# One load for the own half of x, weighed products in PSUM, and a last norm from centred products

**Profiler page.** The page is one execution under the profiler, slowest core; times in us unless marked ns, Lnnn a source line. Parts: engine busy times, 40 slices in busy tenths (PEclk is TensorE's granted clock), DMA queues, the critical chain, the costliest instruction groups (busy, mean ns, idle before and its releaser), DMA issues.

```text
span 62.0 us, 970 instructions; the slowest of 8 cores (58.3 to 62.0 us)
## 1 busy us (share of the span) xinstructions
PE 51.0 (82%) x305; PEld 40.3 (65%) x305; DVE 36.5 (59%) x103; ACT 30.4 (49%) x63; POOL 30.6 (49%) x52
## 2 busy tenths in 40 slices
PE   4993099999979999798899899959999996999000
PEld 1330043778868999697798799949855785798000
DVE  0002003327879934993493769989569999944930
ACT  0633011402799666896446716649857083440230
POOL 6300003999998960049949960442734349500710
PEclk9999955558999999999999999999999999999999
DMA  0687999871000000000000000000000000000022
GB/s 0 135 126 195 311 340 361 302 261 62 0 0 0 0 0 0 0 11 0 0 0 0 0 5 0 11 5 0 0 0 0 5 0 0 0 0 0 0 85 85
DMA packets 1733, 3.56 MB, mean 58 GB/s; under 512 B 192, under 2 KB 1216, under 8 KB 1600
## 3 DMA queue, kind: packets, MB, share of 16 engines
q1 hardware_dynamic: 1296, 3.15, 16.3%
q10 hardware_dynamic: 432, 0.36, 2.8%
HBM read 3.24 MB, written 0.26 MB: 57 GB/s over the span
## 4 chain that ended last, share of the span: by engine, by line
PE 43%; DVE 18%; ACT 12%; DMA 11%; issue 8%; POOL 2%; POOLq 1%; SPq 1%; DVEq 0%
DMA xT_sb<-xt 11%; PE ps L370 5%; ACT h_hi L689 5%; PE ps L454 5%; PE ps L457 4%; PE ps L455 4%; DVE pT_lo L815 4%; DVE h L931 3%; PE ps L403 2%; PE ps L561 2%; ACT x L657 2%; ACT h L642 2%; DVE ps L834 2%; PE ps L417 2%; PE ps L421 2%
## 5 line engine op out<-in xcount | busy, mean ns | idle before, releaser
L454 PE MATMUL ps<-x1T_hi,up_hi 128*128 128x256 f32 (+1 forms) x30 | 9.4, 314 | 0.7 <-issue 0.7
L457 PE MATMUL ps<-x1T_lo,up_hi 128*128 128x256 f32 (+1 forms) x30 | 9.0, 299 | 0.0
L455 PE MATMUL ps<-x1T_hi,up_lo 128*128 128x256 f32 (+1 forms) x30 | 8.9, 296 | 0.0
L797 DVE SCALAR_TENSOR_TENSOR fT_lo<-ps,wb_sb,fT_hi 128x256 fp32r<-128x256 f32 (+1 forms) x3 | 1.7, 573 | 10.9 <-ACT fT_hi L638 10.9
L677 ACT ACTIVATE sg<-ps 128x256 f32<-128x256 f32 (+1 forms) x14 | 5.8, 411 | 4.4 <-PE ps L457 3.7
L642 ACT ACTIVATE h<-scored,nmax 128x1024 f32<-128x1024 f32 x4 | 4.6, 1157 | 4.8 <-DVE nmax L808 4.8
L283 POOL TENSOR_TENSOR up_lo<-up_raw,up_hi 128x256 fp32r<-128x256 f32 (+1 forms) x9 | 6.3, 704 | 0.7
L454 PEld LDWEIGHTS ps<-x1T_hi,up_hi 128*128 128x128 f32 x30 | 5.7, 189 | 1.1 <-issue 1.1
L370 PE MATMUL ps<-xT_sb,wb_sb 128*128 128x256 f32 (+1 forms) x6 | 4.0, 762 | 2.7 <-DMA xT_sb<-xt 2.7
L314 POOL TENSOR_TENSOR h_lo<-h,h_hi 128x512 fp32r<-128x512 f32 x3 | 4.3, 1434 | 3.8 <-ACT h_hi L689 3.8
L925 DVE TENSOR_TENSOR h<-sg,ps 128x256 f32<-128x256 f32 (+1 forms) x11 | 5.0, 459 | 1.6 <-ACT sg L677 1.5
(11 more groups left out here) (134 smaller groups left out, 128.8 us busy)
## 6 DMA issues: line engine op xcount, KB each, us to landing
up_raw<-up SPq DMA_DIRECT2D x1, 1088.0 KB, 11.2
dn_raw<-dn SPq DMA_DIRECT2D x1, 576.0 KB, 12.2
xn_sb<-xn SPq DMA_DIRECT2D x1, 512.0 KB, 8.2
xT_sb<-xt SPq DMA_DIRECT2D x2, 128.0 KB, 5.0
xT_sb<-xt SPq DMA_DIRECT2D x1, 256.0 KB, 7.4
out<-res SPq DMA_DIRECT2D x2, 128.0 KB, 1.7
const_sb<-const ACTq DMA_DIRECT2D x1, 160.0 KB, 7.5
sel_raw<-sel SPq DMA_DIRECT2D x1, 128.0 KB, 11.8
```

Of the source, the lines that this page charges most:

```text
L454: pe.matmul(dst, up_hi[:, u, :], x1T_hi[:, a:e], start=True, stop=False)
L455: pe.matmul(dst, up_lo[:, u, :], x1T_hi[:, a:e], start=False, stop=False)
L457: return pe.matmul(dst, up_hi[:, u, :], x1T_lo[:, a:e], start=False, stop=True)
```

**Starting point.**

| what | before |
|---|---|
| time, median of 3 runs | 63.31 us (63.03 to 63.96) |
| profiled execution: its time, span of the slowest core | 63.77 us, 62.0 us |
| spans of cores 0 to 7 | 58.3, 61.1, 59.7, 61.0, 58.7, 62.0, 58.6, 60.5 us |
| busy on core 5: TensorE, VectorE, ScalarE, GpSimd | 51.0, 36.5, 30.4, 30.6 us |
| granted TensorE clock, 40 slices of 1.55 us, tenths | 9999955558999999999999999999999999999999 |
| landing after issue: x quarters, x other half, constants, band | 5.0, 7.4, 7.5, 6.8 us |
| landing after issue: xn, up, dn | 8.2, 11.2, 12.2 us |

**Computes.**

```python
# x: (4, 1024, 128); E = 16 experts, TOP_K = 2, I = 64
f = x @ W + b
e = einsum('bsd,btd->bst', f, f) + clip(|s - t|, 0, 10) * 0.01
x = layernorm(x + softmax(e) @ f)
router = sigmoid(x @ gate_w + gate_b)
values, indices = top_k(router, 2);  values /= sum(values)
hg, hu = x @ experts_wg, x @ experts_wu            # every expert
all_out = (silu(hg) * hu) @ experts_wd
moe = sum(values * all_out[indices])
shared = (silu(x @ shared_wg) * (x @ shared_wu)) @ shared_wd
out = layernorm(x + shared + moe)                  # (x - mean) / sqrt(var + eps)
```

**Modification.**

- The own half of x comes as one load instead of two. Band and constants move from ScalarE's queue to SyncE's, behind all of x. One more warm-up matmul is run.
- The weighed `h` of pairs 2, 3 and 5 is written back into the PSUM bank of its spread gates instead of SBUF; VectorE splits those three (before: 1, 3 and 5), GpSimd 0, 1 and 4 (before: 0, 2 and 4). The banks of the spread gates change to fit.
- The down products run in a new order, high parts ahead of earlier pairs' low parts.
- The down weights of pairs 6 and 7 are centred (their row mean is subtracted) by ScalarE, and the transposed sum is turned with the identity less 1/128 instead of the identity, so that each row of the result has mean zero. The last norm then needs mean squares alone: VectorE's statistics for one block of a half, a square with accumulation on ScalarE for the other, and no shift.

```diff
-    N_WARM = 9
+    N_WARM = 10
-        W_BANK = (4, 5, 6, 7, 0, 1, 4, 5)
+        W_BANK = (4, 5, 6, 7, 0, 4, 1, 5)
-        DVE_LO = (1, 3, 5)
+        DVE_LO = (2, 3, 5)
+        def weighed(q):
+            return bank(W_BANK[q]) if q in DVE_LO else h[:, q, :]
...
-            sp.dma_start(xT[:, 0:HALF], xt_d[:, 0:HALF]).then_inc(x_in0, 16)
-            sp.dma_start(xT[:, HALF:OWN], xt_d[:, HALF:OWN]).then_inc(x_in1, 16)
+            sp.dma_start(xT[:, 0:OWN], xt_d[:, 0:OWN]).then_inc(x_in, 16)
             sp.dma_start(xT[:, OWN:], xt_d[:, OWN:]).then_inc(x_in2, 16)
+            sp.dma_start(bias[:, T_BAND:T_BAND + N_BAND], band_d).then_inc(band_in, 16)
+            sp.dma_start(const[:], const_d).then_inc(const_in, 16)
             sp.dma_start(xn[:], xn_d).then_inc(xn_in, 16)
...
             act.dma_start(wb[:], wb_d).then_inc(wb_in, 16)
-            act.dma_start(bias[:, T_BAND:T_BAND + N_BAND], band_d).then_inc(band_in, 16)
-            act.dma_start(const[:], const_d).then_inc(const_in, 16)
...
                 if part == 0:
                     pe.wait_ge(wb_in, 16)
-                    pe.wait_ge(x_in0, 16)
-                if part == 1:
-                    pe.wait_ge(x_in1, 16)
+                    pe.wait_ge(x_in, 16)
...
+                pool.tensor_scalar(centre[:], ident, -1.0 / P, None, ALU.add).then_inc(const_ok, 1)
...
-            h_low(2)
+            h_low(1)
...
                 for t in range(half * HT, (half + 1) * HT):
-                    pe.matmul(bank(Y_BANK[t], 0, P), h[:, q, t * P:(t + 1) * P], dn_raw[:, q, :], start=q == N_SPLIT,
-                              stop=False)
-            def transpose_y(half):
+                    last = pe.matmul(bank(Y_BANK[t], 0, P), h[:, q, t * P:(t + 1) * P], dn_c[:, q - N_SPLIT, :],
+                                     start=q == N_SPLIT, stop=q == QN - 1)
+            def turn_y(half):
                 pe.wait_ge(yT_ok, half + 1)
+                pe.wait_ge(const_ok, 4)
                 for t in range(half * HT, (half + 1) * HT):
-                    pe.matmul(bank(Y_BANK[t], 0, P), yT[:, t * P:(t + 1) * P], ident, is_transpose=True, start=False,
-                              stop=True).then_inc(y_ps, 1)
+                    pe.matmul(bank(Y_BANK[t], 0, P), yT[:, t * P:(t + 1) * P], centre[:], start=False, stop=False)
...
-            down(0)
-            down(1)
-            down(2)
-            down(3)
-            down(4)
-            last_split_down(5)
+            down_high(0)
+            down_high(1)
+            down_low(0)
+            down_high(2)
+            down_high(3)
+            down_low(2)
+            down_low(1)
+            down_high(4)
+            down_low(3)
+            down_high(5)
+            down_low(4)
+            down_low(5)
             whole_down(6, 0)
             whole_down(6, 1)
+            turn_y(0)
             whole_down(7, 0)
-            transpose_y(0)
+            turn_y(1)
             whole_down(7, 1)
-            transpose_y(1)
...
+            def square_y(half):
+                t = half * HT + 1
+                act.wait_ge(y_ps, t + 1)
+                act.activation(y_sq[:, half, :], bank(Y_BANK[t], 0, P), ACT.Square, scale=P ** -0.5,
+                               accum_out=squares[:, half, 2:3]).then_inc(square_ok, 1)
+            def centre_dn(n):
+                act.wait_ge(dn_in, 16)
+                act.activation(dn_sum[:], dn_raw[:, N_SPLIT + n, :], ACT.Copy, scale=-1.0 / P,
+                               accum_out=dn_mean[:, n:n + 1]).then_inc(dn_mean_ok, 1)
+                act.wait_ge(dn_mean_ok, n + 1)
+                act.activation(dn_c[:, n, :], dn_raw[:, N_SPLIT + n, :], ACT.Identity,
+                               bias=dn_mean[:, n:n + 1]).then_inc(dn_c_ok, 1)
...
             x1_high(0)
+            centre_dn(0)
...
             silu(5)
+            centre_dn(1)
             silu_logits()
...
             keep_y(1)
+            square_y(0)
+            square_y(1)
...
-                dve.tensor_tensor(h[:, q, :], h[:, q, :], bank(W_BANK[q]), ALU.mult).then_inc(h_ok, 1)
+                dve.tensor_tensor(weighed(q), h[:, q, :], bank(W_BANK[q]), ALU.mult).then_inc(h_ok, 1)
...
+            def mean_squares(half):
+                t = half * HT
+                dve.wait_ge(y_ps, t + 1)
+                dve.bn_stats(stats2[:, half, :], bank(Y_BANK[t], 0, P)).then_inc(stats2_ok, 1)
+                dve.wait_ge(stats2_ok, half + 1)
+                dve.bn_aggr(squares[:, half, 0:2], stats2[:, half, :]).then_inc(aggr2_ok, 1)
+                dve.wait_ge(aggr2_ok, half + 1)
+                dve.wait_ge(square_ok, half + 1)
+                dve.tensor_scalar(var_eps2[:, t:t + HT], squares[:, half, 1:3], EPS, None, ALU.add).then_inc(eps2_ok, 1)
...
-            h_low(1)
             weigh(2)
             weigh(3)
+            h_low(2)
             weigh(4)
+            weigh(5)
             h_low(3)
-            weigh(5)
             weigh(6)
             h_low(5)
             weigh(7)
```

More of the change, by code:

```diff
@@ L37, in build @@
     U_SLOTS = 2
-    N_WARM = 9
+    N_WARM = 10
+    N_SPLIT = 6
     assert OWN == BANK and 2 * I == P and 2 * E == 32 and HT == 2 and NB == 2 and QN == 2 * GROUPS
@@ L85, in build @@
         minus_half = sb("minus_half", [P, HT])
+        centre = sb("centre", [P, P])
+        dn_mean = sb("dn_mean", [P, QN - N_SPLIT])
+        dn_c = sb("dn_c", [P, QN - N_SPLIT, P])
         fT_hi, fT_lo = sb("fT_hi", [P, S], F32R), sb("fT_lo", [P, S], F32R)
@@ L122, in build @@
         yT = sb("yT", [P, OWN])
-        stats2, mean_var2 = sb("stats2", [P, QT, 6]), sb("mean_var2", [P, QT, 2])
-        var_eps2, rstd2, shift2 = sb("var_eps2", [P, QT]), sb("rstd2", [P, QT]), sb("shift2", [P, QT])
+        y_sq, dn_sum = sb("y_sq", [P, 2, P]), sb("dn_sum", [P, P])
+        stats2, squares = sb("stats2", [P, 2, 6]), sb("squares", [P, 2, 3])
+        var_eps2, rstd2 = sb("var_eps2", [P, QT]), sb("rstd2", [P, QT])
         res = sb("res", [P, QT, P])
@@ L144, in build @@
         D_BANK = (2, 3)
-        W_BANK = (4, 5, 6, 7, 0, 1, 4, 5)
+        W_BANK = (4, 5, 6, 7, 0, 4, 1, 5)
         Y_BANK = (6, 7, 0, 1)
-        N_SPLIT = 6
         PIECES = []
@@ L179, in dve_lo @@
             return sum(p in DVE_LO for p in range(q + 1))
-        wb_in, x_in0, x_in1, x_in2, band_in, const_in, xn_in, up_in, dn_in, sel_in, out_done = (sem(n) for n in (
-            "wb_in", "x_in0", "x_in1", "x_in2", "band_in", "const_in", "xn_in", "up_in", "dn_in", "sel_in", "out_done"))
+        wb_in, x_in, x_in2, band_in, const_in, xn_in, up_in, dn_in, sel_in, out_done = (sem(n) for n in (
+            "wb_in", "x_in", "x_in2", "band_in", "const_in", "xn_in", "up_in", "dn_in", "sel_in", "out_done"))
         (pool_step, const_ok, up_ok, dn_hi_ok, dn_lo_ok, half_ok, rstd_ok, h_lo_ok, fill_ok, rstd2_ok, zero_ok, x_lo_ok,
@@ L193, in build @@
         (f_hi_ok, x_hi_ok, p_ok, pT_hi_ok, oT_act_ok, x1_ok, x1T_hi_ok, silu_z_ok, gT_ok, sg_ok, h_hi_ok, sg_sh_ok,
-         hs_hi_ok, sel_ok, yT_ok, res_act_ok, u_ok) = (sem(n) for n in (
+         hs_hi_ok, sel_ok, yT_ok, res_act_ok, u_ok, dn_mean_ok, dn_c_ok, square_ok) = (sem(n) for n in (
             "f_hi_ok", "x_hi_ok", "p_ok", "pT_hi_ok", "oT_act_ok", "x1_ok", "x1T_hi_ok", "silu_z_ok", "gT_ok", "sg_ok",
-            "h_hi_ok", "sg_sh_ok", "hs_hi_ok", "sel_ok", "yT_ok", "res_act_ok", "u_ok"))
+            "h_hi_ok", "sg_sh_ok", "hs_hi_ok", "sel_ok", "yT_ok", "res_act_ok", "u_ok", "dn_mean_ok", "dn_c_ok", "square_ok"))
         (f_lo_ok, max_ok, pT_lo_ok, rz_ok, oT_ok, y_ok, stats_ok, aggr_ok, eps_ok, shift_ok, x1T_lo_ok, zb_ok,
@@ L200, in build @@
          picked_ok, gate_ok, g_hi_ok, g_ok, su_ok, h_ok, h_dve_lo_ok, hf_sh_ok, stats2_ok, aggr2_ok, hs_lo_ok,
-         eps2_ok, shift2_ok, res_ok) = (sem(n) for n in (
+         eps2_ok, res_ok) = (sem(n) for n in (
             "f_lo_ok", "max_ok", "pT_lo_ok", "rz_ok", "oT_ok", "y_ok", "stats_ok", "aggr_ok", "eps_ok",
@@ L204, in build @@
             "top_all_ok", "top_ok", "rest_ok", "sum_ok", "top_rcp_ok", "picked_ok", "gate_ok", "g_hi_ok", "g_ok", "su_ok",
-            "h_ok", "h_dve_lo_ok", "hf_sh_ok", "stats2_ok", "aggr2_ok", "hs_lo_ok", "eps2_ok", "shift2_ok", "res_ok"))
+            "h_ok", "h_dve_lo_ok", "hf_sh_ok", "stats2_ok", "aggr2_ok", "hs_lo_ok", "eps2_ok", "res_ok"))
         SH_PART = 4
@@ L525, in residual, with down_high, down_low @@
                     pe.matmul(bank(D_BANK[half], 0, HALF), ident_2[:], x1T_lo[:, c], start=False, stop=False)
[L527 to L537, removed]
+            def down_high(q):
+                pe.wait_ge(dn_lo_ok, dn_part(q))
+                pe.wait_ge(h_hi_ok, q + 1)
+                for half in range(2):
+                    c = slice(half * HALF, (half + 1) * HALF)
+                    pe.matmul(bank(D_BANK[half], 0, HALF), dn_hi[:, q, :], h_hi[:, q, c], start=False, stop=False)
```

(47 more changed lines are left out.)

**Estimate beforehand.** The prediction took the slowest core's late start and VectorE's chain at the down products to set the end; 2 + 0.9 + 0.4 - 0.5 = 2.8 us off 63.3 us gave 60.5 us, range 59.2 to 62.2 us.

**After the run.** New time over old: 0.911, so faster.

The time fell from 63.5 us (median of 4 runs, 63.03 to 63.96) to 57.9 us (57.7 to 59.42, 4 runs); the ratio is 0.911, with an interval of 0.901 to 0.921. Of two kernels of the experiments (the start alone, the weighed `h` in SBUF), three of four executions showed pairs of cores at a granted clock of 0.83 to 0.84, and the time given for them is that of the one execution without this.

What follows compares the result with a forecast made beforehand.

Steps and rivals of the forecast that it cites:

- About 2 us off the late cores: Start: own half of x as one load, band and constants behind it, near 5.2 to 5.8 us; late cores gain about 2 us.
- the clock, named but not priced: Start of late cores: about half the TensorE clock in slices 6 to 8; with the change it stays up.
- 0.5 us off the early cores: Start of cores that have the second quarter of x early: the single load of the own half costs them 0.5 us less.
- A late one is still the slowest: Whole kernel: late cores 2.8 us less, early ones 1.3 us less, so a late core still sets the time, 60.5 us.
- The down products, 0.9 us: VectorE's chain at the down products: reading from PSUM, one low part moved to GpSimd, saves 0.9 us net.
- The two times 0.6 us on VectorE: Down products: two savings of 0.6 us expected from reading PSUM and moving one low part to GpSimd.
- The deduction for longer work of GpSimd: Down products: GpSimd's longer work may take back some of two times 0.6 us, leaving 0.9 us.
- The last norm, 0.4 us: End, 57.43 to 59.79 us: one of two statistics becomes a square on ScalarE, the shift goes; 0.4 us less.
- Costs 0.3 us on ScalarE and 0.2 us of turning: Costs of the new end: centring the weights on ScalarE perhaps 0.3 us, the longer turning matmuls 0.2 us.
- the sum of 2.8 us: Gain on late cores: 2 (start) + 0.9 (down products) + 0.4 (last norm) - 0.5 (costs) = 2.8 us.
- The feared other side: Start: one load as late as the quarter, clock falls, losses there and in the gates' ScalarE outweigh the end's gain: 63.8 us.

Runs made afterwards that it cites:

- the start alone: Kernel before with one load for the own half of x, band and constants behind x, ten warm-up matmuls, old end: 59.42 us.
- the weighed `h` in SBUF: Changed kernel with the weighed h of pairs 2, 3 and 5 written to SBUF as before, new order kept: 58.99 us against 57.7 to 58.02 us.

**Why the prediction had the direction and missed the size.**

The main cause of the gain is the move of the band's and the constants' loads behind x. With these two loads alone moved to SyncE's queue, the kernel took 60.2 us against 63.6 us: 3.4 of the 5.6 us (2.8 us between the fastest executions of the two). With the own half split in two loads again the changed kernel took 58.2 us, 0.3 us more than with one; with band and constants put back beside x it took 60.1 us. The 256 KB of band and constants had moved at the same time as x, from the second queue, and x came later for it. The Trainium skill, "DMA: Bandwidth & Descriptors", section "Queues, rings and completion order", says that each DMA engine takes turns between the queues that have work for it, a packet at a time; these runs agree, as the same bytes behind x in x's own queue delay it so little that in the profiled execution of the kernel with the move alone no core had its first biased scores after 10.2 us, where five of eight had them between 11.9 and 13.9 us before.

- **"About 2 us off the late cores": mis-sized, and the largest miss.** On the slowest core the first biased scores came 4.42 us earlier (13.88 to 9.46 us). The 2 us was the lateness of the second quarter of x alone. It left out two things that hang on the same loads. The first is the other half of x: its projection stands in TensorE's order ahead of the first scores, so these wait for all of x. On three of the five late cores, 2, 3 and 7, the quarter was in time and TensorE waited 1.54, 2.52 and 2.58 us for the other half. On core 5 that half landed at about 9.0 us before (issued at 1.6 us, 7.4 us to landing) and at 5.4 us after. With the quarter alone in time, core 5 could not have had its first biased scores before about 12.4 us: an estimate from 9.0 us and the 3.4 us that follow at full clock. The second is the clock, named but not priced: from the start of the other half's projection to the first biased scores, the three early cores, at a granted clock of 1.00, took 3.37 to 3.38 us, and cores 2, 3 and 7, with the clock at half for much of it, 4.16 to 4.33 us. That is 0.8 to 1.0 us, and more on core 5, whose quarter was projected at half clock as well; its page shows the lower level in slices 6 to 9, one more than the prediction read. The row of core 3 before, where the projection of the other half starts (columns: start, us, instruction, in brackets the idle time ahead of it and what ended it):

```profile
8.94 1.42 PE L370 MATMUL ps<-xT_sb,wb_sb 128*128 128x512 f32 x2 [2.52 <-DMA xT_sb<-xt]
```

- **"0.5 us off the early cores": too small.** The three early cores had their first biased scores at 10.59, 10.97 and 10.86 us before and at 9.73, 9.39 and 9.00 us after: 0.9 to 1.9 us.
- **"A late one is still the slowest": wrong for the cores that were late before.** Apart from the core that ran at half pace in the profiled execution, the spans lie between 54.9 and 55.9 us. There was also no fixed late core to begin with: in seven more executions of the kernel before, the slowest was core 6, 5, 5, 4, 3 and 5 alike, 4, 0 and 1 alike.
- **The down products, 0.9 us: right mechanism, too small.** The stretch from the first weighing to the copy of the transposed sum fell by 1.54 us, from 8.95 to 7.41. The two times 0.6 us on VectorE were there nearly in full: with the weighed products in SBUF again, the stretch was 8.55 us, 1.14 more. The deduction for longer work of GpSimd had no ground: GpSimd takes over the low part of one pair and gives up that of another, three in both kernels (4.26 us of work on core 5 before, 3.83 us after). The rest, 0.40 us, is what the new order of weighings and products gives, which the prediction put at nothing. The Trainium skill, "GPSIMD Engine Reference", section "1. Specifications", says that GpSimd shares its SBUF interfaces with VectorE and that instructions with two SBUF inputs contend. The rows agree: two SBUF inputs took 1.39 us beside GpSimd and 0.69 us alone, one SBUF and one PSUM input 0.69 us beside it.
- **The last norm, 0.4 us: nearly right.** The stretch that was meant, from the second half's statistics to the end of the last normalised block, went from 2.36 us (57.43 to 59.79) to 2.04 us (51.45 to 53.49), 0.32 us less, with one statistic, one square and no shift.
- **"Costs 0.3 us on ScalarE and 0.2 us of turning": did not show.** In the stretch from the first biased scores to the first weighing the weights are centred; the three early cores needed 31.60 us for it before, and cores 0, 3 and 7 needed 31.55 to 31.59 us after. From the copy to the first statistic, where the sum is turned, core 5 took 1.81 us before (54.80 to 56.61) and 1.67 us after (48.88 to 50.55). ScalarE had gaps for the one, and TensorE turns the first half before it comes to the last products.

So the sum of 2.8 us should have been 4.4 + 1.5 + 0.4 us less 0.2 us at the last transfer, 6.1 us by the spans of core 5. The feared other side, the one load as late as the quarter was, came about only in part, and only with band and constants beside it: then the six passes started at 6.50 and 6.95 us on the two late cores, and even so the kernel took 60.1 us.

**What to carry to other kernels.**

At the start of a kernel, look at every load that runs while the first needed one does, whichever queue issues it: here 256 KB that nothing needed before the first biased scores cost about 3 us from the other queue. Price a late input by all that hangs on it, the later loads and the clock too, and read several cores before calling one of them slow by nature. A two-input operation of VectorE that runs beside GpSimd is worth feeding from PSUM, if a bank is free: here 0.69 against 1.39 us an operation, and 1.14 us of the stretch.

**What was not expected of the hardware.**

- **Half pace did not set in at the same point after a wait.** With the start of before under the new end, core 6 stood idle 3.50 us and then projected the other half in 1.12 us, as at full pace; its granted clock fell only behind that (1.00 from 9 to 10 us, 0.80 from 10 to 11, 0.50 from 11 to 14). On core 5 of the kernel before it was already down when TensorE took up work after 2.68 us of idle time (0.71 from 7.4 to 7.8 us, 0.50 from 7.8 to 8.2).

```profile
9.16 1.12 PE L381 MATMUL ps<-xT_sb,wb_sb 128*128 128x512 f32 x2 [3.50 <-DMA xT_sb<-xt]
```

- **Half pace stood beside a recorded clock of 1.00.** On core 3 of the profiled execution of the changed kernel an idle time of 0.62 us was followed by six passes in 3.78 us (1.99 us on core 0), at a granted clock that the records give as 1.00. The same holds of core 0 with band and constants beside x (3.62 us) and of core 1 of the kernel before, where 512-column products took 0.63 us, as on core 5 at a granted clock of 0.50. The changed kernel's execution with such a core took 59.42 us, 1.3 us and more above its others. What made these cores slow stays open.

```profile
5.80 3.78 PE L380 MATMUL ps<-xT_sb,wb_sb 128*128 128x256 f32 x6 [0.62 <-DMA wb_sb<-wb]
```

- **An earlier start stops paying.** Core 2 of the changed kernel had its first biased scores at 8.58 us but needed 32.46 us from there to the first weighing, where cores 0 and 7 (9.73 and 9.78 us) needed 31.55 and 31.57 us. The chain that ended last on it goes through the load of xn and then GpSimd, with hardly a gap, up to the first norm (columns: start, us, what):

```profile
2.58 6.84 DMA xn_sb<-xn
9.47 0.62 POOL x_hi L280
...
21.80 0.73 POOL up_lo L295
22.54 0.69 POOL rstd L301
```

The root of the first norm stands behind GpSimd's splitting of x and of the up weights, and that waits for xn. The new centring matrix is a link of this chain too, 0.50 us on GpSimd. On this core that is the next limit of the start; on cores 0, 3 and 4 the chain begins with the load of the weights, on the other four with the warm-up matmuls.
